# A graph layer's product side placed four steps sooner at the start of the pipeline, with four blocks normed beforehand instead of twelve

## What was changed

The product stages (from the selection and m_hi to the store) of blocks 0 to 7 are placed four steps sooner, those of 8 to 11 two steps sooner, and the two steps left free after each group stay empty; from block 12 on all is as before. The two stores of blocks 8 to 11 keep their step. Only blocks 0 to 3 are normed ahead of step 0; blocks 4 to 7 are normed in steps 5 to 8, blocks 8 to 11 in steps 11 to 14, with the statistics of 8 to 11 in step 5. The split of b2 moves into step 3 and its copy on ScalarE into step 6; m_hi of pairs 2 and 3 stands one step later than its place would be. SyncE no longer waits for the store of group 0 on its own, holds edge_attr of groups 1 and 2 and x of blocks 4 to 7 until group 0 is gathered, and loads x of blocks 8 to 11 after the first message loads. GpSimd normalises group 1 between the gathers of group 2, makes two constants later, and does group 2 after the first relative(). The rest of the x loads on ScalarE move four steps later.

```diff
--- before.py
+++ after.py
@@ -59,12 +59,13 @@
 ZERO_DMAS = NODES // 125 * D // ZERO
 G_STEPS = 10
 G_DENSE = 4
-assert X_EARLY >= EARLY and UB % Z_SLOTS == UB % EA_SLOTS == AHEAD % Z_SLOTS == UP % V_SLOTS == 0
+assert X_EARLY == EARLY == 12 and UB % Z_SLOTS == UB % EA_SLOTS == AHEAD % Z_SLOTS == UP % V_SLOTS == 0
 
 B2_TAIL = 12
 B2_LAG = 9
 
 
+NORMED = 4
 GATHER_LEAD = 3
 Z_LAG = 5
 SUM_LAG = 7
@@ -288,6 +289,20 @@
             if not isinstance(i, int) or 0 <= i * U + c < N_BLOCKS:
                 stage(i, c)
 
+        def block_at(place):
+
+            return place + 4 if place < 4 else place + 2 if 6 <= place < 10 else None
+
+        def run_product(stage, i, c, lag):
+
+            i, c = i + (c - lag) // U, (c - lag) % U
+            if isinstance(i, int) and -4 <= i * U + c < (8 if lag == STORE_LAG else 12):
+                n = block_at(i * U + c)
+                if n is not None and not (lag == STORE_LAG and n >= 8):
+                    stage(0, n)
+            elif not isinstance(i, int) or 0 <= i * U + c < N_BLOCKS:
+                stage(i, c)
+
         def is_last(i, c):
             return isinstance(i, int) and i * U + c == LAST
 
@@ -382,10 +397,15 @@
             with nc.allow_non_contiguous_dma(reason="124 elements once"):
                 nc.sync.dma_start(dst_i[1:EP, 0:1], dst_rows[0:EP - 1, EC - 1:EC]).then_inc(s_dst, 16)
 
-            for c in range(0, X_EARLY, 2):
-                load_x(sp, 0, c)
-                if c < 2 * AHEAD:
-                    load_attr(c // 2, c // 2)
+            load_x(sp, 0, 0)
+            load_attr(0, 0)
+            load_x(sp, 0, 2)
+            for half in range(2):
+                sp.wait_ge(xs_gathered[0][half], 32)
+            load_attr(1, 1)
+            load_x(sp, 0, 4)
+            load_x(sp, 0, 6)
+            load_attr(2, 2)
 
             start_regs = [sp.alloc_register(f"window_start{w}") for w in range(WINS)]
 
@@ -414,9 +434,14 @@
                 if not known or g + UB < N_GROUPS:
                     sp.dma_start(ind_t[:, q, :, :].rearrange("p s j -> p (s j)"), indices[bass.ds((g + UB) * 128, 128), :]
                                  ).then_inc(ind_loaded[q], 16)
+                if known and g == 0:
+                    return
                 sp.wait_ge(v_stored, 16 * g + 16)
-                for b in range(0 if known and g == 0 else 4 if known and g == N_GROUPS - 1 else 2):
+                for b in range( 4 if known and g == N_GROUPS - 1 else 2):
                     load_messages(2 * g - 2 + b, (2 * q - 2 + b) % V_SLOTS)
+                if known and g == 1:
+                    load_x(sp, 0, 8)
+                    load_x(sp, 0, 10)
 
             def in_any_order():
 
@@ -495,8 +520,6 @@
             nc.gpsimd.memset(b2_ones[:], 1.0).then_inc(s_pool, 1)
             for w in range(WINS):
                 iota(base[:, :, w], [[2 * BLOCK, UP]], first=TILES * CUTS[w])
-            iota(offs[:], [[1, TILES], [TILES, WP]])
-            iota(g_col_t[:], [[1, 128]]).then_inc(s_pool, 1)
 
             def gather(slot, use, j):
 
@@ -561,20 +584,28 @@
                     nc.gpsimd.tensor_tensor(rel[:, p, :], v_t[:, s, :, D], base[:, p, :], ALU.subtract).then_inc(rel_ready, 1)
 
             def step(i, c):
+                if isinstance(i, int) and i * U + c == 0:
+                    relative(0, 1)
+                    normalise_early(2)
                 run_edges(gather_ahead, i, c, -GATHER_LEAD)
-                if (c - RELATIVE_LAG) % 2 == 1:
-                    run(relative, i, c, RELATIVE_LAG)
+                if (c - RELATIVE_LAG) % 2 == 1 and not (isinstance(i, int) and i * U + c == 0):
+                    run_product(relative, i, c, RELATIVE_LAG)
                 run_edges(normalise_edges, i, c, Z_LAG)
 
             pool.wait_ge(s_ind, 16)
-            for g in range(AHEAD):
+            for g in range(2):
                 for j in range(TILES):
                     gather(g, 0, j)
-                if g > 0:
-                    normalise_early(g - 1)
+            normalise_early(0)
+            gather(2, 0, 0)
+            gather(2, 0, 1)
+            normalise_early(1)
+            gather(2, 0, 2)
+            gather(2, 0, 3)
+            iota(offs[:], [[1, TILES], [TILES, WP]])
+            iota(g_col_t[:], [[1, 128]]).then_inc(s_pool, 1)
             for c in range(GATHER_LEAD):
                 gather_ahead(0, c)
-            normalise_early(AHEAD - 1)
 
             def in_any_order():
                 with pool.Fori(0, G_ROUNDS) as t:
@@ -697,6 +728,7 @@
             ve.tensor_tensor(gap[:, 0, 0:STARTS - 1], row[:, 1:STARTS], row[:, 0:STARTS - 1], ALU.subtract)
             dve.wait_ge(s_pool, 6)
             ve.tensor_tensor(gap[:, 1, 0:STARTS - 1], row[:, 0:STARTS - 1], reach[:, 0:STARTS - 1], ALU.subtract)
+            early_edge_scales(0)
             link(ve.scalar_tensor_tensor(out=low[:, 1:2], in0=ps_b[0:1, 0:1], scalar=0.5, in1=low[:, 2:3],
                                          op0=ALU.is_gt, op1=ALU.add))
             link(ve.tensor_reduce(low[:, 0:1], gap[:, :, 0:STARTS - 1], AX.XY, ALU.max))
@@ -704,38 +736,36 @@
             ve.scalar_tensor_tensor(out=flag[:], in0=low[:, 0:1], scalar=WIN_EDGES + 0.5, in1=low[:, 1:2],
                                     op0=ALU.is_gt, op1=ALU.add).then_inc(s_flag, 1)
 
-            def early_nodes(k):
-                for c in range(k * BATCH, (k + 1) * BATCH):
+            def early_nodes(blocks):
+                for c in blocks:
                     last = node_stats(0, c)
-                last.then_inc(s_early, 1)
-
-            early_edge_scales(0)
-            early_nodes(0)
+                    if c % BATCH == BATCH - 1:
+                        last.then_inc(s_early, 1)
+
+            def split_b2():
+                dve.wait_ge(s_prm, 64)
...
+
+            early_nodes((0, 1, 2, 3))
+            early_edge_stats(1)
             early_sum(0)
-            early_edge_stats(1)
+            early_edge_scales(1)
             early_scales(0)
-            early_edge_scales(1)
-            early_nodes(1)
+            early_nodes((4, 5))
             early_sum(1)
+            early_nodes((6, 7))
+            early_edge_stats(2)
+            early_edge_scales(2)
             early_scales(1)
-
-            dve.wait_ge(s_prm, 64)
...
-
-            early_edge_stats(2)
-            early_nodes(2)
-            early_edge_scales(2)
-            early_scales(2)
-            early_sum(2)
 
             def rows_stats(i, c):
 
@@ -810,18 +840,26 @@
                                  x_t[:, c, :, :].rearrange("p j f -> p (j f)"), ALU.add).then_inc(o_ready, 1)
 
             def step(i, c):
+                if isinstance(i, int) and i * U + c == 1:
+                    early_sum(2)
+                if isinstance(i, int) and i * U + c == 3:
+                    split_b2()
+                if isinstance(i, int) and i * U + c == 5:
+                    early_nodes((8, 9, 10, 11))
+                if isinstance(i, int) and i * U + c == 7:
+                    early_scales(2)
                 run(rows_stats, i, c)
-                run(add, i, c, ADD_LAG)
+                run_product(add, i, c, ADD_LAG)
                 batch_ended = c % BATCH == 0
                 if batch_ended:
                     run(reciprocals, i, c, 1)
-                run(add_b2, i, c, B2_LAG)
+                run_product(add_b2, i, c, B2_LAG)
                 if (c - SELECT_LAG) % 2 == 1:
-                    run(select, i, c, SELECT_LAG)
+                    run_product(select, i, c, SELECT_LAG)
                 if batch_ended:
                     run(node_factor, i, c, 1)
                 if (c - LOW_LAG) % 2 == 1:
-                    run(edge_low, i, c, LOW_LAG)
+                    run_product(edge_low, i, c, LOW_LAG)
                 if batch_ended:
                     run(offsets, i, c, 1)
                 if (c - SUM_LAG) % BATCH == 0:
@@ -829,9 +867,11 @@
 
             def in_any_order():
 
-                dve.wait_ge(s_early, EARLY // BATCH)
-                dve.wait_ge(h_ready, EARLY)
-                for k in range(X_EARLY // 2):
+                dve.wait_ge(s_early, 2)
+                dve.wait_ge(h_ready, NORMED)
+                chain[0] = links_before
+                split_b2()
+                for k in range(4):
                     dve.wait_ge(x_loaded[k], 16)
                     dve.sem_inc(x_seen, 1)
                 ve.memset(zeros, 0.0).then_inc(g_zeros, 1)
@@ -904,6 +944,7 @@
                 dense(LAST)
 
             dve.wait_ge(s_pool, 7)
+            links_before = chain[0]
             with dve.If(ordinary(dve) == 0):
                 pipeline(dve, step, ADD_LAG)
             with dve.Else():
@@ -986,38 +1027,43 @@
             early_edge_std(0)
             early_nodes(0)
             early_edge_std(1)
-            normalise(0, 0)
-            normalise(0, 1)
+            for c in range(3):
+                normalise(0, c)
             early_nodes(1)
-            for c in range(2, 6):
```

(81 more changed lines are left out.)

## What the kernel has to compute

```python
# x (100000, 128), src and dst (25000,) sorted by dst, edge_attr (25000, 128), all fp32
h = jnp.maximum(_layernorm(x, axis=-1), 0.0)
msg = jax.nn.relu(h[src] + edge_attr)
agg = jax.ops.segment_sum(msg, dst, num_segments=x.shape[0])
u = jax.nn.relu(((1.0 + eps) * h + agg) @ W1 + b1)
return x + u @ W2 + b2
```

## Baseline

| | |
|---|---|
| median of 3 runs | 614.71 us (613.95 to 614.78) |
| the profiled execution, its own time / span | 614.65 us / 612.9 us |
| busy: PE, DVE, ACT, POOL | 564.5, 552.7, 565.2, 335.7 us |
| 40 to 50 us: busy PE, DVE, ACT, POOL | 4.22, 3.79, 5.77, 8.17 us of 10 |
| 50 to 60 us | 9.61, 7.43, 5.29, 8.81 us of 10 |
| 60 to 80 us | 20.00, 20.00, 13.66, 14.61 us of 20 |
| 80 to 100 us | 20.00, 19.02, 20.00, 11.62 us of 20 |
| 200 to 550 us | 350.00, 335.18, 350.00, 202.46 us of 350 |
| 580 to 613 us | 28.63, 19.90, 22.47, 0.74 us of 33 |
| granted PE clock | 1.00 in every stretch |

### Profiler output for the unedited kernel

The page is one execution under the profiler, slowest core; times in us unless marked ns, Lnnn a source line. Parts: engine busy times, 40 slices in busy tenths (PEclk is TensorE's granted clock), DMA queues, the critical chain, the costliest instruction groups (busy, mean ns, idle before and its releaser), DMA issues.

```text
span 612.9 us, 15671 instructions
## 1 busy us (share of the span) xinstructions
PE 564.5 (92%) x3631; PEld 456.1 (74%) x3631; DVE 552.7 (90%) x1423; ACT 565.2 (92%) x1332; POOL 335.7 (55%) x571
## 2 busy tenths in 40 slices
PE   1009999999999999999999999999999999999997
PEld 0006788788788887887888878878878888788785
DVE  3846999999999999999999999999999999998874
ACT  0584699999999999999999999999999999999993
POOL 7668755645665655655575556655656656521100
PEclk9999999999999999999999999999999999999999
DMA  7467789989989989998889989999899899885423
GB/s 254 137 193 235 235 291 282 314 283 293 295 282 292 302 269 299 301 275 295 286 269 318 287 269 298 298 272 318 272 275 318 273 290 306 264 264 195 135 106 146
DMA packets 123885, 162.22 MB, mean 265 GB/s; under 512 B 19987, under 2 KB 58128, under 8 KB 123852
## 3 DMA queue, kind: packets, MB, share of 16 engines
q10 hardware_dynamic: 53122, 99.67, 48.9%
q1 hardware_dynamic: 64458, 49.32, 26.6%
q0 software_dynamic: 6272, 12.86, 7.0%
HBM read 97.39 MB, written 64.40 MB: 264 GB/s over the span
## 4 chain that ended last, share of the span: by engine, by line
PE 90%; POOL 3%; DMA 2%; DVE 2%; ACT 2%; issue 1%; ACTq 0%; POOLq 0%; DVEq 0%
PE ps_o L1095 28%; PE ps_u L1085 28%; PE ps_h L1078 16%; PE ps_h L1070 14%; PE ps_o L1091 3%; DMA xs_t<-in_x,ind_t 2%; POOL xs_t L503 1%; ACT h_t L947 1%; POOL z_t L520 1%; DVE stats L620 0%; ACTq L361 0%; DVE e_stats L639 0%; POOL reach L474 0%; DVE low L702 0%; DVE z_t L657 0%
## 5 line engine op out<-in xcount | busy, mean ns | idle before, releaser
L947 ACT ACTIVATE h_t<-x_t,nbias,rstd 128x128 f32<-128x128 f32 x784 | 383.4, 805 | 1.9 <-DVE nbias L770 1.4
L1095 PEld LDWEIGHTS ps_o<-w_sb,uT 128*128 128x128 f32 x1568 | 205.4, 191 | 81.8 <-issue 68.6
L503 POOL DMA_INDIRECT xs_t<-in_x,ind_t x196 | 201.2, 1027 | 52.6 <-issue 51.0
L1085 PE MATMUL ps_u<-hT,w_sb 128*128 128x512 f32 x392 | 207.1, 610 | 0.6 <-ACT hT L960 0.6
L1095 PE MATMUL ps_o<-w_sb,uT 128*128 128x128 f32 x1568 | 206.2, 275 | 0.0
L965 ACT ACTIVATE uT<-ps_u,b_sb 128x512 f32<-128x512 f32 x196 | 194.9, 994 | 3.6 <-PE ps_u L1085 3.6
L960 ACT ACTIVATE hT<-ps_h 128x512 f32<-128x512 f32 x196 | 177.4, 905 | 5.8 <-PE ps_h L1078 5.6
L809 DVE TENSOR_TENSOR o_t<-ps_o,x_t 128x512 f32<-128x512 f32 x196 | 133.6, 681 | 32.7 <-PE ps_o L1095 30.8
L1070 PE MATMUL ps_h<-ident,h_t 128*128 128x128 f32 x784 | 119.0, 275 | 34.8 <-issue 34.8
L620 DVE BATCH_NORM_STATS2 stats<-x_t 128x6 f32<-128x256 f32 x392 | 147.3, 418 | 0.0
L520 POOL TENSOR_SCALAR z_t<-xs_t,rstd,nbias 128x128 f32<-128x128 f32 x184 | 85.8, 472 | 82.7 <-DVE nbias L770 82.5
(11 more groups left out here) (82 smaller groups left out, 224.6 us busy)
## 6 DMA issues: line engine op xcount, KB each, us to landing
out<-o_t ACTq DMA_DIRECT2D x97, 512.0 KB
x_t<-in_x ACTq DMA_DIRECT2D x91, 512.0 KB, 6.2
v_t<-msgs SPq DMA_DIRECT2D x294, 66.0 KB, 3.3
msgs<-z_t SPq DMA_DIRECT2D x48, 264.0 KB
ea_t<-in_edge_attr SPq DMA_DIRECT2D x48, 256.0 KB, 5.4
xs_t<-in_x,ind_t POOLq DMA_INDIRECT x196, 3.4
x_t<-in_x SPq DMA_DIRECT2D x6, 512.0 KB, 10.5
ind_t<-in_indices SPq DMA_DIRECT2D x43, 4.0 KB, 5.3
```

Source lines behind the costliest of these rows:

```text
L503: pool.indirect_dma_start(out=xs_t[:, slot, j, :], out_offset=None, in_=x, in_offset=bass.IndirectOffsetOnAxis(ap=ind_t[:, slot, 0, j:j + ...
L947: last = sc.activation(h_t[:, c % H_SLOTS, j, :], x_t[:, c, j, :], ACT.Relu, bias=nbias[:, k, o + j:o + j + 1], scale=rstd[:, k, o + j:o + ...
L1085: te.matmul(ps_u[c % 2][:], w1_sb[:], hT[:, c % 4, :], start=True, stop=True).then_inc(psu_ready, 1)
L1095: last = te.matmul(ps[:, 128 * j:128 * j + 128], uT[:, c % 4, 128 * j:128 * j + 128], w2_sb[:], start=(j == 0 and not b2_by_pe(i, c)), sto ...
```

## Forecast, written ahead of the run

The prediction took ACT to bound the middle of the run, PE being full too. Its terms, -2.1 (hT and uT), -1.0 (loads) and +0.4 (POOL's order), summed to -2.7 us, giving 612.0 us, between 607.5 and 616.0.

## Measured

Run time stayed within half a per cent, down by 0.44%.

The new kernel takes 612.05 us (median of 9 runs, 609.75 to 613.2) against 614.23 us before (9 runs, 613.87 to 616.53); the ratio is 0.9956, 95% interval 0.9944 to 0.9968, so it is 0.44% faster. The profiled execution took 611.50 us, its span is 609.8 us (before 612.9 us).

A forecast was written before the change was run, and what follows sets the result against it.

The forecast's parts named there:

- two more blocks of hT and uT done when ACT becomes full: By step 17, near 70 us: the new kernel has two more blocks of hT and uT done, 2.1 us sooner at the end.
- That ACT is the limit of the middle: Middle of the run: PE and ACT both full, ACT the limit at about 2.83 us a block, never idle from 80 to 580 us.
- That the end follows ACT's undone work: End of the run: it moves only by what ACT has behind it when it becomes full, near 70 us.
- 608.7 us if PE alone were the limit: Rival for the whole run: with PE alone as the limit all six us come through, 608.7 us; no chance of its own given.
- The first matmul: Start of the run: PE's first matmul near 39 us instead of 45.27 us, six us sooner.
- pair 0 no longer needs the store of group 0: Start of the run: pair 0 needs neither the store of group 0 nor steps 0 to 3, so PE begins six us sooner.
- the moved norms of eight blocks: ACT, 40 to 80 us: 12.5 us of h_t fit into 15.3 us of idle time; the rest cannot hold the six us.
- What paces the steps hardly moves: Steps up to 17: the gathered rows set the pace and hardly move; POOL's order costs tenths, later loads gain perhaps 1 us.
- The loads: Start of the run: later loads of x and edge_attr let the first gather land perhaps 1 us sooner, counted as -1.0 us.
- The +0.4 us for GpSimd's order: Steps up to 17: the changed order of work on POOL (GpSimd) costs some tenths, counted as +0.4 us.
- The way to a slower kernel: Before step 3's statistics ACT idles about 12 us, cannot fill later gaps; 3 us more idle gives 617.5 us; slower 0.20.

## Looking back

### Why the prediction was right in size and wrong in several steps

**The main cause.** The 2.2 us come from the earlier places of the product side, not from the new order ahead of step 0 or the held loads. With all else of the change kept and the product stages of blocks 0 to 11 back at their old steps, the kernel took 614.54 us, the time of the kernel before (ratio 0.9995, interval 0.9987 to 1.0004); with them moved it takes 612.05 us (ratio 0.9956). (That kernel also norms blocks 4 to 7 and 8 to 11 at other steps. With those of blocks 4 to 7 alone moved into ACT's idle time the kernel took 612.9 us, no gain; those of 8 to 11 were not moved alone.) The prediction put this term at two more blocks of hT and uT done when ACT becomes full, 2 x 1.05 = 2.1 us; the two medians differ by 2.5 us. Its size was right, and so was what it counts. ACT's hT and uT up to 72 us, kernel before, then the new one (xcount, busy us, mean ns, idle before):

```profile
L960 ACT ACTIVATE hT<-ps_h 128x512 f32<-128x512 f32 x9 | 5.3, 593 | 3.5 <-PE ps_h L1078 3.3 <-issue 0.2
L965 ACT ACTIVATE uT<-ps_u,b_sb 128x512 f32<-128x512 f32 x7 | 4.8, 682 | 1.7 <-PE ps_u L1085 1.7
...
L1001 ACT ACTIVATE hT<-ps_h 128x512 f32<-128x512 f32 x11 | 6.5, 590 | 2.3 <-PE ps_h L1124 1.2 <-DVE o_t L839 0.7 <-issue 0.5
L1006 ACT ACTIVATE uT<-ps_u,b_sb 128x512 f32<-128x512 f32 x9 | 6.1, 676 | 0.1
```

Two more of each, and 50 rows of h_t against 48. With the product stages at their old steps it is 9 and 7 again.

**That ACT is the limit of the middle** was right. ACT's starts lie 2.84 us apart a block near 300 us with no idle time. Taking the b2 matmul from PE, which would have freed up to 17 us if PE were the limit, brought 0.9 us (611.13 us), no more than the noise, and PE then waited for ACT. Taking a row of h_t from ACT as well let the blocks follow 2.73 to 2.75 us apart (the time as a whole rose to 621.78 us, by stalls of ACT that are told below). The page shows PE and ACT full alike, and the tenths cannot tell them apart; the distances between starts and the wait lines of a relieved kernel can. The Trainium skill, Perfetto Trace Analysis, section Identifying the Most-Contended Engine, calls matmul busy time a poor measure of how close TensorE is to its limit and occupancy of ScalarE a fair one. This case agrees: from 100 to 550 us PE is busy 447.9 of 450 us without being the limit, and ACT, the limit, 450.0.

**That the end follows ACT's undone work** holds to within 1.7 us. Busy time of ACT and of PE up to 100 us, and the span, in the profiled executions:

| kernel | ACT busy to 100 us | PE busy to 100 us | span |
|---|---|---|---|
| before | 62.78 | 55.90 | 612.9 |
| product side at its old steps, the rest new | 63.69 | 55.45 | 612.8 |
| new, h_t of 4 to 7 in the gap | 63.34 | 60.58 | 612.7 |
| new, loads at once | 63.78 | 61.31 | 611.9 |
| new | 65.69 | 61.21 | 609.8 |
| new, pairs 2 to 5 early, and h_t in the gap | 68.08 | 63.37 | 607.5 |
| new, pairs 2 to 5 early | 67.71 | 63.55 | 607.1 |

ACT's busy time plus the span is 674.8 to 676.5 us in all seven. That is bookkeeping in part: ACT has the same work in all, about 565 us, and no idle time from 100 to 550 us, so what it lacks at 100 us is left for the end; that ACT is the limit rests on the relieved kernels above. PE's plus the span runs from 668.3 to 673.3 us. Its two highest sums, h_t in the gap and loads at once, are of executions in which the granted clock was 0.66 or 0.67 from 70 to 75 us (614.42 and 613.45 us, the slowest of their kernels); without them it runs to 671.0. In the new kernel PE has 5.3 us more behind it at 100 us than before and the span is 3.1 us shorter, so 2.2 us of PE's lead are lost to idle time after that. So the forecast that PE's early lead would not come through whole (608.7 us if PE alone were the limit) was right.

**The first matmul** was forecast near 39 us, six us sooner. PE transposed block 0 at 26.73 us, 18.5 us sooner than before, and made its first sum at 33.93 us, 12.8 us sooner. Two steps failed. The size of the lead was too small: in the kernel before, PE's first matmul stood behind a wait for ACT's copy of b2, which began at 43.51 us, after all twelve norms, and the change moves that wait behind the first block. With the product side at its old steps the transposes came at 26.69 us all the same, and the first sum at 42.87 us, so the earlier places give 8.9 of the 12.8 us. (The reason given, that pair 0 no longer needs the store of group 0, is not so: its messages are loaded at 25.80 us, 3.0 us after the store of group 1 is issued at 22.77 us, and the wait between them counts both stores.) And the mechanism that eats the lead: the prediction said that the moved norms of eight blocks (12.5 us of ACT) leave too little idle time to hold it. ACT still had 6.2 us of idle time from 40 to 80 us, and the norms of four of the blocks put back into its earlier idle time left the kernel at 612.9 us.

**"What paces the steps hardly moves"** was right as a number, 0.9 us at gather 5, and wrong in its reason. GpSimd takes its work in order, and the earlier places put relative() of pair 2 (the offsets from which the selection matrix is made) ahead of the next gathers and of normalising group 3. It waits there 4.72 us for messages on their way through memory, and the 5.1 us by which group 2 was stored sooner shrink to 0.8 us at group 3. With pairs 2 to 5 loaded early from rows of group 0 the kernel took 608.6 us, 3.5 us less: that is the largest single piece of the lost lead that was found. In the new kernel the trace has 4.35 us from the store of group 2 to its landing, and 4.28 us for the load behind it. The Trainium skill, DMA: Bandwidth & Descriptors, section Anatomy of one DMA — SWDGE (gpsimd) path, gives for DMAs that GpSimd issues a fixed cost of about 2 us, spent mostly on the receipt of the write; the stores here are issued by SyncE. If the fit given there held for them, the store of 264 KB would take an estimated 2.6 us, less than the 4.35 us measured.

**The loads** were given 1.0 us. They did bring the store of group 1 from 24.97 to 22.77 us, and with the old loads the kernel took the same time, 612.08 us. No gain of that term was measured at the end: by that kernel alone to about 1 us, and with the loads held and the product side at its old steps the ratio to the kernel before was 0.9995, a gain of 0.3 us, and at most 0.8 us by its interval. That 612.0 us was met to 0.05 us is luck in part: the forecast started from a median of 614.71 us where nine runs gave 614.23 us, and its sum of -2.7 us is 0.5 us more than the 2.2 us between the medians. The +0.4 us for GpSimd's order was not measured by itself.

**The way to a slower kernel**, ACT idle before step 3's statistics, did happen in part (8.19 us idle before the std at 37.66 us, where about 12 were feared), but it was paid back: ACT was busy 9.79 us of 40 to 50 us, where it had 5.77. (3 us on top of 614.7 us would be 617.7 us, not the 617.5 us given.)

**What stays open.** The lead of the store of group 3 alone is worth nothing: with the old places it came at 44.38 us, 4.7 us sooner than in the new kernel, and the time was that of the kernel before. The store of group 5, too, came 1.4 us later in the new kernel than before (70.69 against 69.31 us), and yet it ended sooner. So the loss of lead at group 3 is seen, but that it is what costs time at the end is not shown; the 3.5 us of the early loads take away several waits at once. Which wait holds the steps from 50 to 70 us in that kernel was not isolated, nor how much more than 3.5 us the trip through memory costs; the twelve extra issues of SyncE took 5.69 us themselves.

### What to carry to other kernels

Where two engines look full, take a little work from each in turn and see which one begins to wait; the end then follows the idle time of that engine alone, and a head start of another engine is worth only what it lets the limiting one do sooner. When stages are moved forward in a program, look at every engine that issues them in order: a wait that was met before can now stand in front of work that feeds the whole chain. And an early lead is read in what the limiting engine has done when it stops being idle (here two more hT and uT at 72 us), not at the first matmul, and not at one link of the chain that feeds it: here group 3 was stored soonest in a kernel that gained nothing.

### What the runs showed of the hardware

A loop can stand still for 5.4 to 5.6 us a pass while instructions are read. With one h_t instruction less a block and no b2 matmul, ACT stood still five times in steps of about 71.7 us, one pass of the loop, with no wait that the profile names. The queue of instruction reads moved 46 packets in place of 21: three in each of the five stalls, and none from 150 to 500 us in the kernel that lacked only the b2 matmul. The Trainium skill, Runtime: NRT & Kernel Launch, section Instruction fetch mechanics, says that a taken branch to a place outside the window that is held must fetch it first; this fits the packets and the stalls, of which there are five in a loop of six passes, one for each jump back. Why the kernel with more instructions in that loop does not stall was not shown.

PE's clock fell after each of these stalls. In that kernel, PE after 4.36 us without work, and the stretch from there:

```profile
304.18 2.06 PE L1131 MATMUL ps_u<-hT,w_sb 128*128 128x512 f32 x2 [4.36 <-ACT hT L1001]
```

```profile
304.00:306.30 2.30, 2.12 (x4) 1.10 (x5) 0.00 (x0) 2.30 (x7) 1.49 (x4) 0.55 0.90 287
```

Two matmuls took 2.06 us where 1.02 us is usual, at a granted clock of 0.55 in that stretch, so nearly all of it at 1.2 GHz of 2.4. At the very start of the run matmuls are as slow (2.08 us for the first two of ps_u, at 38.90 us in the new kernel), but the granted clock is given as 1.00 there: the length of the instructions is that of the slow level where the profile's clock does not show it.

The clock can also differ between executions of one kernel. With the loads issued at once, with the norms in ACT's idle time and without the b2 matmul, the profiled executions had a granted clock of 0.66 or 0.67 from 70 to 75 us, after five us in which PE was busy 3.07, 4.08 and 3.50 us; each was the slowest of its kernel (613.45, 614.42 and 613.70 us; the others took from 610.77 to 613.66 us). The new kernel's profiled execution had PE busy only 2.94 us of those five and kept 1.00. What decides it was not shown; a difference of 1 or 2 us between two single profiled executions can be this.
